# A cross-attention kernel: a reordered round, inputs turned on the host, the norms of the first attention moved to ScalarE

### What is the reference?

```python
# layer 0: queries x, keys and values ctx
q, k, v = relu(x @ Wq + bq), relu(ctx @ Wk + bk), relu(ctx @ Wv + bv)
s = where(mask[:, None, :, None], q @ k.T / sqrt(8), 1e-9)     # per head
x0 = layernorm(softmax(s) @ v + x) * gamma + beta
...
# layers 1 and 2, the same form: _mha = softmax(q @ k.T / sqrt(8)) @ v @ wo + bo
sa = _mha(tgt, tgt, ...);   x = layernorm(tgt + sa)            # tgt = x0, the output of layer 0
ca = _mha(x, src, ...);     x = layernorm(x + ca)              # src = ctx
ff = relu(x @ ff_w1 + ff_b1) @ ff_w2 + ff_b2
x = layernorm(x + ff)
```

### What does the change do?

- The host hands over x and ctx turned as well (`turned`), so tiles of layer 0 need no turn on TensorE and no copy on ScalarE. x itself is still loaded, for the residual.
- The mask and the value bias of layer 0 are added by bf16 products: the mask row is one bf16 row, and the fp32 value bias is split into three bf16 rows that sum to it (`lay_bias_parts`).
- A new order of the round on every engine. On TensorE the output projection and the scores of the next tile come right after the first half of the score turns, and the value products behind them. The output projection is written beside the scores (the unused columns of a score bank), no longer into the tail bank; it may be written once the tile's subtractions are done.
- The maxima of a tile are one reduction of 128 x 1024 in place of two of 128 x 512.
- Residual and moments of a tile run one round later (i-4), the norm too (i-5).
- The norms of layer 0 run on ScalarE as scale and shift (`norm` there, for `g.n < 8`), with the shift made on GpSimd (`shift_by`); all later norms stay on VectorE.
- The lists of the start and of the feed-forward end are reordered to match.

```diff
+            sp.dma_start(xcT[:, 0, 1, :], turned_t[:, 0, 1, :]).then_inc(turned_loaded[0], 16)
...
-                    last = nc.tensor.matmul(q_at(g), ident[:, g.tile:g.tile + 1].to_broadcast([P, P]), lay[:, 0, :],
+                    last = nc.tensor.matmul(q_at(g), tile_of[:, g.tile:g.tile + 1].to_broadcast([P, P]), lay_masks[:, :],
                                             start=False, stop=True)
...
-                    last = nc.tensor.matmul(v_at(g), ident[:, 0:1].to_broadcast([P, P]), lay[:, 1, :],
+                    last = nc.tensor.matmul(v_at(g), one[:, :].to_broadcast([P, P]), lay_bias[:, :],
                                             start=False, stop=True)
...
             def project_out(g):
                 pe.wait_ge(attn_copied, g.later() + 1)
-                if g.n == G - 3:
-                    pe.wait_ge(attn_ready, G - 1)
-                nc.tensor.matmul(tail_bank[:, TAIL_Y:TAIL_Y + P], attnT[:, g.par, :], w_o[:, g.layer - 1, :],
+                pe.wait_ge(shift_ready[1], min(g.n + 4, G))
+                if g.later():
+                    pe.wait_ge(an.z_ready, g.n)
+                nc.tensor.matmul(score_banks[:, Y_STRIP, Y_AT:Y_AT + P], attnT[:, g.par, :], w_o[:, g.layer - 1, :],
                                  start=True, stop=True).then_inc(y_done, 1)
...
             for i in range(1, FFN_AT):
                 project_keys(Tile(i + 2))
                 project_queries(Tile(i + 2))
                 project_values(Tile(i + 2))
-                if exists(i - 3) and Tile(i - 3).layer:
-                    turn_attn(Tile(i - 3))
-                weigh_values(Tile(i - 1), 0)
-                weigh_values(Tile(i - 1), 1)
-                if exists(i + 3):
-                    turn_inputs(Tile(i + 3))
-                else:
-                    f_turn(0)
+                turn_scores(Tile(i), 0)
+                if i == 3:
+                    project_b_v()
                 if exists(i - 3) and Tile(i - 3).layer:
                     project_out(Tile(i - 3))
-                turn_scores(Tile(i), 0)
-                if i == 2:
-                    project_b_v()
                 score(Tile(i + 1))
+                weigh_values(Tile(i - 1))
+                if not exists(i + 3):
+                    f_turn(0)
+                elif Tile(i + 3).layer:
+                    turn_inputs(Tile(i + 3))
+                if exists(i - 2) and Tile(i - 2).layer:
+                    turn_attn(Tile(i - 2))
+                turn_scores(Tile(i), 1)
                 turn_back(Tile(i - 1))
-                turn_scores(Tile(i), 1)
...
             for i in range(1, FFN_AT):
                 exponentials(Tile(i - 1), 1)
-                if exists(i - 3) and Tile(i - 3).layer:
-                    copy_attn(Tile(i - 3))
+                if exists(i - 5):
+                    norm(Tile(i - 5))
                 take_keys(Tile(i + 2))
                 take_queries(Tile(i + 2))
+                exponentials(Tile(i), 0)
+                if i == 1:
+                    take_values(Tile(2), 0)
+                    take_values(Tile(2), 1)
                 take_values(Tile(i + 2), 0)
+                take_values(Tile(i + 2), 1)
                 copy_ot(Tile(i - 1))
-                if exists(i + 3):
+                if not exists(i + 3):
+                    f_copy(0)
+                elif Tile(i + 3).layer:
                     copy_inputs(Tile(i + 3))
-                else:
-                    f_copy(0)
-                exponentials(Tile(i), 0)
-                take_values(Tile(i + 2), 1)
+                if exists(i - 2) and Tile(i - 2).layer:
+                    copy_attn(Tile(i - 2))
...
+            def norm(g):
+
+                if on_act(g.n):
+                    slot = g.slot
+                    act.wait_ge(an.shift_made, sum(on_act(n) for n in range(g.n + 1)))
+                    nc.scalar.activation(state[:, g.tile, :], an.z[:, slot, :], ACT.Identity,
+                                         bias=an.shift[:, slot:slot + 1], scale=an.rstd[:, slot:slot + 1])\
+                        .then_inc(normed_by_act, 1)
...
             for i in range(0, G):
-                maxima(Tile(i), 0)
-                if exists(i - 4):
-                    mean(an, i - 4)
-                maxima(Tile(i), 1)
-                if i == 3:
+                maxima(Tile(i))
+                if i == 4:
                     add_b_v()
                 shift(Tile(i), 0)
+                if exists(i - 4):
+                    attn_residual(Tile(i - 4))
                 shift(Tile(i), 1)
+                if exists(i - 5):
+                    norm(Tile(i - 5))
                 if exists(i - 2):
                     invert(Tile(i - 2))
-                if exists(i - 3) and Tile(i - 3).layer:
-                    attn_residual(Tile(i - 3))
-                if exists(i - 2):
                     normalise(Tile(i - 2))
-                if exists(i - 3) and not Tile(i - 3).layer:
-                    attn_residual(Tile(i - 3))
-                if exists(i - 3):
-                    moments(an, i - 3)
                 if exists(i - 4):
-                    norm(Tile(i - 4))
+                    moments(an, i - 4)
+                    mean(an, i - 4)
```

More of the change, by code:

```diff
@@ L49 @@
 LOAD_OF = {t: n for n, tiles in enumerate(LOADS) for t in tiles}
+X_HALF = TILES // 2
 class Tile:
@@ L261, in exists, with on_act, wait_normed @@
             return 0 <= n < G
+        def on_act(n):
+            return n < TILES
+        def wait_normed(engine, n):
+            count = sum(on_act(m) == on_act(n) for m in range(n + 1))
+            engine.wait_ge(normed_by_act if on_act(n) else normed_by_dve, count)
         def hid_at(f, c):
-            bank = proj_bank if f < 2 or f % 2 == 0 else score_banks[:, 3, :]
+            bank = proj_bank if f < 2 or f % 2 == 1 else score_banks[:, 3, :]
             return bank[:, c * P:(c + 1) * P]
@@ L306, in _ @@
         def _(pe):
-            def turn_first(into, source, loaded):
-                pe.wait_ge(loaded, 16)
-                nc.tensor.transpose(score_banks[:, into, 0:P], source[:, 0, :], ident[:, :]).then_inc(first_turned, 1)
             def turn_inputs(g):
-                if g.layer == 0:
-                    pe.wait_ge(c_loaded[LOAD_OF[g.tile]], 16)
-                    pe.wait_ge(x_loaded[LOAD_OF[g.tile]], 16)
-                else:
[L317 to L324, removed]
+                wait_normed(pe, g.n - TILES)
+                if g.n > TILES:
+                    pe.wait_ge(in_copied, g.n - TILES)
+                nc.tensor.transpose(ot_bank[:, IN_AT:IN_AT + P], state[:, g.tile, :], ident[:, :])\
+                    .then_inc(in_turned, 1)
             def project_keys(g):
@@ L328, in project_keys @@
                     pe.wait_ge(w_first_loaded, 16)
-                pe.wait_ge(in_copied, g.n + 1)
+                if g.layer == 0:
+                    pe.wait_ge(turned_loaded[LOAD_OF[g.tile]], 16)
+                else:
+                    pe.wait_ge(in_copied, g.n - TILES + 1)
                 if g.n == TILES:
@@ L392, in turn_scores, with weigh_values @@
                 last.then_inc(scores_turned[h], 1)
[L394 to L409, removed]
+            def weigh_values(g):
+                pe.wait_ge(v_ready, g.n + 1)
+                if g.n:
+                    pe.wait_ge(ot_copied, g.n)
+                else:
+                    pe.wait_ge(k_ready, 2)
+                if exists(g.n + 3) and Tile(g.n + 3).layer:
+                    pe.wait_ge(in_copied, g.n + 3 - TILES + 1)
+                elif not exists(g.n + 3):
+                    pe.wait_ge(f_copied, g.n + 3 - G + 1)
+                if g.n - 2 >= TILES:
+                    pe.wait_ge(attn_copied, Tile(g.n - 2).later() + 1)
+                for h in range(2):
+                    pe.wait_ge(pt_ready[h], g.n + 1)
+                    for b in range(2):
+                        for c in range(HP):
+                            last = nc.tensor.matmul(
+                                ot_bank[32 * c:32 * c + 2 * VC, h * P + b * S:h * P + (b + 1) * S],
+                                Vx[:, g.slot, b, h * HP + c, :, :], PT[:, g.par, h, c, b * S:(b + 1) * S],
+                                start=True, stop=True)
+                last.then_inc(pv_done, 1)
             def turn_back(g):
@@ L424, in turn_attn @@
                 pe.wait_ge(attn_ready, g.n + 1)
[L425 to L429, removed]
+                if g.n == G - 1:
+                    pe.wait_ge(attn_copied, Tile(G - 2).later() + 1)
                 nc.tensor.transpose(attn_t(g), attn[:, g.par, :, :], ident[:, :]).then_inc(attn_turned, 1)
@@ L513, in _ @@
             project_values(Tile(2))
+            pe.wait_ge(ident_set, 1)
+            turn_scores(Tile(0), 0)
+            score(Tile(1))
             turn_scores(Tile(0), 1)
@@ L588, in _ @@
         def _(act):
-            def copy_first(into, source, turned):
-                act.wait_ge(first_turned, turned)
```

(57 more changed lines are left out.)

315 lines of the change are left out of this document (169 added, 146 removed).

### What does the profiler show before the change?

One profiled execution on the slowest core, in us unless ns is written; L12 is line 12 of the kernel. 1 busy time (PEld: TensorE's weight loads), 2 busy tenths in 40 slices (PEclk: granted clock), 3 DMA queues, 4 the chain that ended last, 5 costly groups with the idle time before them and its releaser, 6 DMA issues.

```text
span 131.3 us, 4999 instructions; the slowest of 8 cores (129.1 to 131.3 us)
## 1 busy us (share of the span) xinstructions
PE 119.8 (91%) x1817; PEld 92.6 (71%) x1817; DVE 102.7 (78%) x288; ACT 93.4 (71%) x299; POOL 77.5 (59%) x173
## 2 busy tenths in 40 slices
PE   7898589999999999999999999999999998999660
PEld 6666567878766666776766866668767778999650
DVE  4235607499999999999888998888998687767982
ACT  4326767887688898888888788888878657567430
POOL 6013171336676778867767768667676155765862
PEclk9999999999999999999999999999999999999997
DMA  4689800000000000000000000000000000000111
GB/s 66 160 190 246 251 14 0 7 0 5 2 5 0 2 5 0 7 5 0 0 5 0 7 0 7 0 0 5 5 0 0 5 2 2 27 0 20 37 48 40
DMA packets 4266, 3.87 MB, mean 29 GB/s; under 512 B 377, under 2 KB 3714, under 8 KB 4242
## 3 DMA queue, kind: packets, MB, share of 16 engines
q1 hardware_dynamic: 4050, 3.42, 10.2%
q0 software_dynamic: 32, 0.07, 0.3%
q10 hardware_dynamic: 160, 0.07, 0.2%
HBM read 3.03 MB, written 0.52 MB: 27 GB/s over the span
## 4 chain that ended last, share of the span: by engine, by line
PE 83%; ACT 5%; issue 3%; DVE 2%; DMA 2%; POOL 1%; POOLq 0%; ACTq 0%
PE pt_bank L390 18%; PE score_banks L376 11%; PE ot_bank L404 10%; PE tail_bank L420 6%; PE proj_bank L336 5%; PE ot_bank L321 4%; PE score_banks L473 4%; PE proj_bank L356 4%; PE proj_bank L346 4%; PE proj_bank L462 3%; PE tail_bank L436 2%; DMA c_in<-ctx 2%; ACT Vx L633 2%; ACT hidT L684 1%; PE proj_bank L360 1%
## 5 line engine op out<-in xcount | busy, mean ns | idle before, releaser
L945 POOL TENSOR_TENSOR Kx<-KT,own_head 128x256 f32<-128x256 f32 x47 | 28.1, 618 | 25.1 <-ACT KT L614 25.1
L762 DVE TENSOR_REDUCE row_max<-score_banks 128x8 f32<-128x512 f32 x48 | 32.1, 676 | 10.9 <-PE score_banks L376 10.9
L642 ACT ACTIVATE PT<-pt_bank 128x512 f32<-128x512 f32 x48 | 28.7, 598 | 7.2 <-PE pt_bank L390 7.2
L390 PE MATMUL pt_bank<-ident,shifted 128*128 128x128 f32 x192 | 29.5, 276 | 1.6 <-ACT PT L642 0.6
L770 DVE TENSOR_TENSOR shifted<-score_banks,row_max 128x512 f32<-128x512 f32 x48 | 30.7, 681 | 0.0
L390 PEld LDWEIGHTS pt_bank<-ident,shifted 128*128 128x128 f32 x192 | 21.3, 141 | 6.4 <-issue 6.0
L633 ACT ACTIVATE Vx<-proj_bank 64x64 f32<-64x64 f32 x96 | 21.3, 222 | 1.7 <-PE proj_bank L360 0.6
L962 POOL TENSOR_TENSOR a_scaled<-state,wide_rows 128x128 f32<-128x128 f32 x24 | 10.9, 455 | 15.2 <-DVE state L822 15.2
L376 PE MATMUL score_banks<-Kx,QT 32*64 32x256 f32 x384 | 17.0, 410 | 0.0
L404 PE MATMUL ot_bank<-PT,Vx 128*18 128x64 f32 x768 | 15.4, 221 | 0.0
L954 POOL TENSOR_TENSOR a_rstd<-a_var_eps,neg_half 128x1 f32<-128x1 f32 x24 | 13.8, 574 | 2.0
(11 more groups left out here) (93 smaller groups left out, 221.6 us busy)
## 6 DMA issues: line engine op xcount, KB each, us to landing
wide_rows<-wide SPq DMA_DIRECT2D x1, 704.0 KB, 9.8
w<-weights SPq DMA_DIRECT2D x2, 256.0 KB, 9.5
out<-state SPq DMA_DIRECT2D x8, 64.0 KB, 1.6
w_kqv<-weights SPq DMA_DIRECT2D x1, 384.0 KB, 10.3
c_in<-ctx SPq DMA_DIRECT2D x1, 256.0 KB, 5.7
state<-x SPq DMA_DIRECT2D x1, 256.0 KB, 8.1
w_qv<-weights SPq DMA_DIRECT2D x1, 128.0 KB, 3.6
c_in<-ctx SPq DMA_DIRECT2D x1, 128.0 KB, 3.8
```

The lines of the kernel that those rows point to most:

```text
L390: last = nc.tensor.transpose(pt_bank[:, c * P:(c + 1) * P], shifted[:, g.par, h, 2 * c:2 * c + 2, :], ident[:, :])
L642: nc.scalar.activation(PT[:, g.par, h, :, :].rearrange("p c q -> p (c q)"), pt_bank[:, :], ACT.Exp, scale=SCALE).then_inc(pt_ready[h], 1)
L762: nc.vector.tensor_reduce(row_max[:, g.par, h, :].rearrange("p (r h) -> p r h", h=OWN), scores(h), AX.X, ALU.max).then_inc(max_ready[h], 1)
L945: last = nc.gpsimd.tensor_tensor(Kx[:, g.par, b, :, :], keys, own, ALU.mult)
```

### How fast was the old version?

| | before |
|---|---|
| time, median of 3 runs | 133.13 us |
| the profiled execution: its own time | 133.13 us |
| its span on the slowest core (core 1) | 131.3 us |
| spans of the 8 cores | 129.1 to 131.3 us |
| granted TensorE clock, cores | 0.990 to 0.998 |
| PE busy / PE weight loads | 119.8 us (91%) / 92.6 us (71%) |
| VectorE (DVE) busy | 102.7 us (78%) |
| ScalarE (ACT) busy | 93.4 us (71%) |
| GpSimd (POOL) busy | 77.5 us (59%) |
| PE's share of the chain that ended last | 83% |

### What did the forecast say?

It took a loop through scores, maxima, subtractions and output projection to bound the steady rounds. Gains of 3.2 (layer 0), 3.2 (later rounds), 2 (start) and 0.4 us (end) made 8.8, so 124.3 us, 8 in 10 within 120.8 to 129.0.

### What happened to the run time?

New time over old: 0.9913, so faster.

The changed kernel takes 131.73 us (median, 131.59 to 132.52, 6 runs); the kernel before took 133.01 us beside it. The ratio is 0.9913, with a 95% interval of 0.9884 to 0.9941: faster by 0.9%, or 1.3 us, where 8.8 us were forecast.

A forecast was written before the change was run, and what follows sets the result against it.

The forecast's parts named there:

- The rounds: Steady rounds: about 8 of layer 0 gain 0.4 us each, about 14 later ones 0.23 each; 3.2 us from either group.
- The steady round: Rounds after layer 0: 3.8 us against 4.03 before, a gain of 0.23 us in each of about 14.
- the loop of scores, maximum, subtractions and output projection: Later rounds' limit: 0.7 scores, 0.1 hand-over, 1.2 reduction, 1.3 subtractions, 0.2 residual, 0.3 projection: 3.8 us.
- the way through the projection: Later rounds, last subtraction to next scores: only the small output projection stands between, 0.3 us.
- the strongest way to a slower kernel: ScalarE's exponentials and copies in a row, TensorE's turn-back waiting: longer ring, rounds of 4.2 us, 135 us; slower 0.07.
- Ten VectorE operations a round fit into that only just: VectorE in later rounds: its ten operations just fit into the 3.8 us round.
- Layer 0: Layer 0 rounds at 3.6 us: less TensorE work, no projection in the loop, norm off VectorE; about 8 gain 0.4 each.
- The start: Start, ScalarE the queue: input copies and turns go, first keys no longer wait for them; gain 2 us.
- The end: End: last output projection before two feed-forward products that hide its norm, residuals and norms a round later; gain 0.4 us net.

The follow-up runs named there:

- the ring opened: Changed kernel with the input turn ahead of the value products, in the tail bank, and the turn-back a round later: 131.28 us, ratio to before 0.9855.
- the interleaved list: Changed kernel with input turn early, turn-back a round later, and moments of tile i-4 between VectorE's reciprocal and product: 131.06 us, ratio to before 0.9839.

### Why was the prediction wrong?

The main cause of the measured outcome: nearly the whole gain, 3.1 us (median of the cores; 3.5 on the slowest), is made before the fourth maximum, where tile 2's projections have a PSUM bank of their own and no longer wait for value copies. With that bank and its place in ScalarE's order taken back alone, 2.5 us of it went and the kernel took as long as the old one (133.60 us, ratio 0.9999, 0.9926 to 1.0073). The rounds, from which 6.4 us were expected, gave none: the early ones stayed (35.0 us for 35.1), and the later ones became longer, 4.11 us for 4.03 and ten of them 41.4 for 40.4, because TensorE and ScalarE wait for each other in them. The end lost 0.8 us more.

**The steady round, forecast 3.8 us, measured 4.11: this step failed.** The forecast took the loop of scores, maximum, subtractions and output projection as the limit, at 3.8 us. It was mis-sized, and it was not the limit. Its length is 4.03 us, seen where nothing else limits (with the input turn moved early, the turn-back a round later, and the norms of tiles 8 to 16 on ScalarE). The term that was short is the way through the projection: from the end of the last subtraction to the next scores it takes 0.50 us (81.50 to 82.00), not 0.3; the other terms, 0.79 for scores and hand-over, 1.26 for the maximum and 1.48 for the subtractions with the residual, were off by 0.06 us at most. So even without a ring above it this loop would have gained nothing over the old round of 4.03 us. Above that loop lies a longer ring: attention turn, copy of OT, copy of the turned input, keys. TensorE's weight loads waited 9.2 us in all for the copy of OT (ScalarE's copy of the value products). With the input turn moved early and the turn-back a round later, and nothing else, that wait fell to 0.4 us and the round to 4.06 us; with two operations of VectorE's list exchanged, so that it became shorter, and nothing else, the round stayed at 4.11 us. So VectorE was not the limit, though it is 82% busy, and TensorE, 89% busy, was stopped every round. The forecast did name this ring, as the strongest way to a slower kernel, with rounds of 4.2 us, and gave it too little weight: the round was nearer to that than to 3.8, though the kernel did not become slower, as that way had it (135 us).

**"Ten VectorE operations a round fit into that only just": they don't fit.** With one maximum in place of two the list has nine operations, and from the maximum to the end of the last of them it takes 3.91 us in the changed kernel (77.18 to 81.09), against 3.6 before with ten (a round of 4.03 less 0.43 idle). Three operations now follow directly the one they depend on (maximum and subtraction, reciprocal and product, statistics and their aggregate), where the old order put others between. One reduction of 1,024 columns took 1.26 us with its hand-over, and the two of 512 had taken 1.27 us with an aggregate between them: the wide form saved nothing.

**Layer 0, forecast 0.4 us a round, measured none.** The forecast took 4.0 us as the old round there, from a round near 80 us, which is one of layer 2. The nine rounds up to the 13th maximum took 35.1 us before, 3.90 each, and 35.0 after. The forecast's 3.6 us was nearly reached in the best of them (3.68), not in the mean. The same loop, without the projection, sets these rounds: 1.26 for the maximum, 1.51 for the subtractions with the residual, 0.15 to the scores and 0.79 to the next maximum make 3.71 us, and every second round takes 3.93 us, as the residual between the subtractions takes longer when it starts just behind a GpSimd product (core 4 of the changed kernel):

```profile
38.64 0.46 POOL L995 TENSOR_TENSOR a_scaled<-state,wide_rows 128x128 f32<-128x128 f32 x1
...
38.71 0.53 DVE L809 TENSOR_TENSOR a_z<-attn,state 128x128 f32<-128x128 f32 x1
...
42.64 0.30 DVE L809 TENSOR_TENSOR a_z<-attn,state 128x128 f32<-128x128 f32 x1
```

Five of the nine old rounds took only 3.75 to 3.78 us, so little was left to gain. With the turned inputs as the only change to the old kernel, these nine rounds took 34.5 us, 0.6 less, and the kernel was no faster.

**The start, forecast 2 us, measured 3.1: right in sign, wrong in cause.** The turns and copies of the inputs were credited. With these alone removed from the old kernel the fourth maximum came after 24.1 us (23.7 before) and the kernel took 132.65 us (0.9986, 0.9956 to 1.0016). Without them the next keys waited for the value copies instead, up to 1.18 us at a time. What the bank alone would bring to the old kernel was not run: there the input copy queues behind the same eight value copies, and tile 2's projections stand behind tile 1's scores, while the changed kernel has them ahead. The 2.5 us are what the bank is worth in the new order, with turned inputs.

**The end, forecast a gain of 0.4 us, measured a loss of 0.8.** The forecast counted what the later output projection hides, and not what VectorE's list waits for: the finish of the first feed-forward tile waits 2.3 us for GpSimd's root and holds up the last attention tile, for which TensorE waits 1.6 us. The old list had that finish ahead of the same tile too, but no wait for such a root was over 1.0 us there. With the finish moved behind the tile, and nothing else changed, the last stage took 30.9 us in place of 31.6, against 30.8 in the old kernel.

Which engine does the later norms was tried only with the ring opened: there the move from VectorE to ScalarE brought the rounds from 4.06 to 4.03 us, 0.3 us in ten.

### What carries over to other kernels?

Before a loop through one pair of engines is priced, walk each engine's list once around the round and write down every wait that points back to an engine which itself waits for this one; the longest such ring sets the round, and the busy shares (89% and 82% here) do not show which it is. Give a product that waits for a bank to be emptied a bank of its own before moving work off an engine: taking one free PSUM bank away at the start cost 2.5 us here, while removing two turns and a copy per tile from the old kernel brought nothing. And take the old round of each stage from that stage, not from a neighbour.

### What did the runs show of the hardware?

A VectorE operation with one tensor in SBUF and its result in SBUF (the norm, 128 x 128 fp32, with a scalar per partition) took 0.34 us while GpSimd was idle or in small operations, and 0.61 and 0.76 us where it ran beside GpSimd's 128 x 256 product of two SBUF tensors; in the second case it had even started 0.06 us ahead of the product by the trace. In the rounds where it was so stretched (nine with the ring opened, core 4, and nine with the interleaved list as well, core 1) its end lay 0.08 us behind the end of the first of GpSimd's two products, whether it took 0.61, 0.65 or 0.76 to 0.78 us, and GpSimd's product kept its 0.61 us. The residual of layer 0, with two tensors in SBUF, did the same: 0.28 us alone, 0.53 us beside a 128 x 128 product of GpSimd, and its end 0.15 us behind that product's. Subtractions and maxima, which read PSUM, kept their 0.69 and 1.2 us. That agrees with what the Trainium skill, in "SBUF — State Buffer", section "SBUF: two separate sides", says of the ports that VectorE and GpSimd share: an exclusive lock for a whole instruction, and no split of bandwidth. The same section of the Trainium skill gives the ports to whichever of the two starts first; by the starts in the trace that does not hold for the norm that began 0.06 us ahead and still ended behind the product. That the lock is the cause here was not isolated by a run of its own.

In the first 12 us some cores ran their fp32 passes 0.21 us apart, later 0.11 us, though the granted clock is given as 1.00 in those stretches; the second maximum came at 11.9 to 13.7 us on different cores of one execution. In the changed kernel, between 8 and 10 us, a pair of value passes takes 0.53 us to the next product on core 5, at a granted clock of 1.00, and the same 0.53 us on core 6, where the granted clock reads 0.50 (the level of 1.2 GHz); core 3, whose second maximum is the first of all, has 0.28 us for such a pair at 1.00. So the slow cores keep the pace of the lower level, whatever their record says. What puts some cores there and not others was not settled.
